# A down projection of five passes instead of six in the expert loops of a two-layer attention and mixture-of-experts kernel

## The chip, the cores and the metric

The kernel runs on one core of a Trainium2 chip. The metric is the device time of one execution in microseconds (us); the time of a kernel is the median of its timed runs. Besides, one execution of the kernel before was recorded by the hardware profiler, and every row below comes from it. The engines are PE (TensorE, the matrix engine; PEld is its weight load), DVE (VectorE), ACT (ScalarE), POOL (GpSimd) and SP (SyncE, which issues DMAs here).

## The reference

The input x has 2048 tokens of 256 elements. Four residual steps follow one another: a linear attention with gating, a mixture of experts (MoE) with 16 experts of which each token takes 6, a causal attention with 16 heads, and a second MoE with 16 experts, of which each token takes 4, and a shared expert. What the change touches is the experts' part of both MoE steps:

```
for e in range(E):                              # layer 0: K = 6 of 16
    g = h @ w_gate[e].T
    u = h @ w_up[e].T
    out = jax.nn.silu(g) * u @ w_down[e].T
    y = y + cw[:, e:e + 1].astype(x.dtype) * out
...
for e in range(E):                              # layer 1: K = 4 of 16
    a = _swiglu(xt @ expert_up_w[e].T)
    out = out + cw[:, e:e + 1] * (a @ expert_down_w[e].T)
```

The hidden width is 176 (HID), the model width 256 (D). The weights w_down are 176 x 256 for each expert, so the down projection contracts over 176 rows.

## The kernel before

Only the tokens that chose an expert are computed. The kernel writes the normalised tokens, sorted by expert, into a region in DRAM, and works through it in tiles of 128 tokens; a tile belongs to one expert. The program has 87 tiles for layer 0 and 79 for layer 1, the most that can be needed. The two expert loops lie at about 240 to 447 us and 673 to 853 us of the span.

Products are made in fp32r with each operand split into a high and a low part. `three` (L1407) issues the three matmuls of such a product: high by high, high by low, low by high. The weights of an expert lie side by side in `experts_hi` and in `experts_lo` (in the profile, `arena`), 608 KB each: the up projection, then the down projection. Both are loaded in advance; their split into high and low parts is done in quarters of an expert, the high part by ACT (`experts_high`, L812) and the low part by DVE (`experts_low`, L1226). Some of the quarters are split before a loop (20 in layer 0, 12 in layer 1), and the rest during its first 16 iterations, three or four quarters per tile. This stretch is called the split stage below, and the tiles behind it the steady stage.

All engines run the same tile loop with an order written by hand, a few tiles apart. In iteration i:

- PE (`expert_tiles`, L1650) transposes the rows xg of tile i+1 (L1659, two matmuls), makes the up projection of tile i (six matmuls of 352 columns, L1409 to L1411), transposes h of tile i-1 (L1684, two matmuls, each 88 of its 176 columns), and makes the down projection of tile i-2: two times `three`, over 88 rows of h each, so six matmuls of 256 columns.
- ACT (L856) copies the high part xTe_hi of tile i+1 (L862), splits its piece of the weights (L812), takes silu of tile i (L867), copies the high part hTe_hi of tile i-1's transposed h (L874), and scales the result of tile i-2 into ys (L882). There are four ys buffers (YS = 4, L69), so ys of tile j waits until the scatter of tile j-4 has landed.
- DVE (L1265) makes the low part xTe_lo of tile i+1 (L1271), the low part of the weights' piece (L1226), the product he of tile i (silu times up, L1282) and the low part hTe_lo of tile i-1 (L1288).
- POOL (`add_results`, L646) issues for each tile an indirect DMA that adds the 128 rows of ys into the sums in DRAM (L660; `sums` in layer 0, `last` in layer 1 in the profile). It waits for ys of the tile (`ey_evac`) and for the landing of the scatter three tiles back, and at the first tiles of an expert also for that of two tiles back, by a number that is read from a table (`landed`), because two experts may add to the same row of the sums. In layer 0 it does four small steps of a norm (`norm_scale`) ahead of the scatter of tile 26.
- SP (`load_rows`, L449) loads the rows xg of a tile and its two columns of meta (row address and weight), four tiles ahead.

Behind layer 0's loop, SP loads the sums when all scatters have landed (`all_scattered`); behind layer 1's, the last loads (L559) wait for the count of scatters of tiles that hold tokens.

## Time and profile before

| | us |
|---|---|
| median of three timed runs | 874.99 |
| lowest and highest of them | 871.06, 878.69 |
| the profiled execution, its own time | 879.8 |
| its span in the profile | 878.0 |
| busy in the span: PE, DVE, ACT, POOL | 748.2, 515.3, 438.1, 524.2 |
| granted clock of PE, mean | 0.923 |

The busy times are of the whole span. A matmul counts as busy until its modelled end, so that a PE which is busy all the time can still be slowed by what feeds it. In rows of the timeline, the first two numbers are the start and the duration of an instruction in us; behind the line come the operation, what it writes and reads, and in brackets the time that the engine sat idle before it and the last signal that came in that time.

### The profile page before, as it was taken

Reading aid. Unit: us, or ns where it says so; the run is one execution under the profiler, and the core shown is the slowest. Engines: PE = TensorE matmul, PEld = TensorE weight load, DVE = VectorE, ACT = ScalarE, POOL = GpSimd, SP = SyncE. Lnnn points to the kernel's source line nnn. Section 1 sums busy time; section 2 is a strip of 40 time slices with the busy share of each in tenths; the row PEclk is TensorE's granted clock in tenths of the full one; section 3 lists DMA queues with packets and bytes.
Section 4 is the critical chain, followed back from the end, with each engine's and each line's share of the span. In section 5 each row is a group of like instructions: output and inputs, shape, how many; then the busy total and the mean of one; then the engine's idle time right before and its main releaser. Section 6 shows DMA issues by size and latency. Waiting matters only on the chain. (4 is left out here: it accounts for less than half of the span.)

```text
span 878.0 us, 19858 instructions
## 1 busy us (share of the span) xinstructions
PE 748.2 (85%) x5085; PEld 631.1 (72%) x5085; DVE 515.3 (59%) x1371; ACT 438.1 (50%) x1058; POOL 524.2 (60%) x496
## 2 busy tenths in 40 slices
PE   5986779999699999999878787949877989999980
PEld 2665658878588999999724544537766889999980
DVE  5374746799486555554346568544657865555541
ACT  3144456555387666665433345324325866666640
POOL 3086627778356777676534345376771656767753
PEclk9998869999899999999977889857999999999995
DMA  9800027898467888988666734127864768887787
GB/s 298 268 1 25 25 82 265 299 313 295 168 103 106 125 168 124 171 126 151 104 184 245 271 138 144 63 94 281 350 247 138 114 93 124 130 124 121 126 162 225
DMA packets 118952, 144.68 MB, mean 165 GB/s; under 512 B 34976, under 2 KB 102176, under 8 KB 116640
## 3 DMA queue, kind: packets, MB, share of 16 engines
q1 hardware_dynamic: 88416, 101.59, 37.6%
q0 software_dynamic: 30432, 41.83, 26.9%
q8 instruction: 50, 0.82, 0.4%
q14 instruction: 54, 0.44, 0.2%
HBM read 91.07 MB, written 57.31 MB: 169 GB/s over the span
## 5 line engine op out<-in xcount | busy, mean ns | idle before, releaser
L660 POOL DMA_INDIRECT sums<-ys,meta x87 | 134.9, 1551 | 81.3 <-ACT ys L882 51.0
L660 POOL DMA_INDIRECT last<-ys,meta x79 | 124.4, 1574 | 80.8 <-ACT ys L882 47.2
L636 POOL DMA_INDIRECT region<-row_buf,place_idx x136 | 141.9, 1043 | 41.1 <-issue 40.7
L1409 PE MATMUL psum<-experts_hi,xTe_hi 128*128 x332 | 123.3, 371 | 9.8 <-issue 4.9
L1271 DVE TENSOR_TENSOR xTe_lo<-psum,xTe_hi 128x256 fp32r<-128x256 f32 x166 | 70.3, 423 | 101.7 <-ACT xTe_hi L862 101.0
L882 ACT ACTIVATE ys<-psum,meta 128x256 f32<-128x256 f32 x166 | 78.8, 474 | 69.3 <-PE psum L1411 54.0
L1409 PE MATMUL psum<-experts_hi,hTe_hi 88*128 x332 | 107.7, 324 | 0.2
L1411 PE MATMUL psum<-experts_hi,xTe_lo 128*128 x332 | 107.8, 325 | 0.0
L1410 PE MATMUL psum<-arena,xTe_hi 128*128 x332 | 107.6, 324 | 0.0
L1411 PE MATMUL psum<-experts_hi,hTe_lo 88*128 x332 | 93.9, 283 | 0.0
L1410 PE MATMUL psum<-arena,hTe_hi 88*128 x332 | 93.3, 281 | 0.0
L867 ACT ACTIVATE work<-psum 128x176 f32<-128x176 f32 x166 | 52.8, 318 | 74.2 <-PE psum L1411 71.3
L1282 DVE TENSOR_TENSOR work<-work,psum 128x176 f32<-128x176 f32 x166 | 55.8, 336 | 53.3 <-ACT work L867 52.8
L1409 PEld LDWEIGHTS psum<-experts_hi,xTe_hi 128*128 128x128 f32 x332 | 62.8, 189 | 18.8 <-issue 16.9
L1659 PE MATMUL psum<-ident,xg 128*128 128x128 f32 x332 | 64.6, 276 | 7.5 <-DMA meta<-region 7.5
L1288 DVE TENSOR_TENSOR hTe_lo<-psum,hTe_hi 88x256 fp32r<-88x256 f32 x166 | 69.6, 419 | 2.2 <-ACT hTe_hi L874 2.1
L862 ACT CAST xTe_hi<-psum 128x256 fp32r<-128x256 f32 x166 | 60.5, 364 | 11.4 <-PE psum L1659 9.6
L690 POOL TENSOR_TENSOR work<-work,smax 128x1024 f32<-128x1024 f32 x16 | 30.5, 1908 | 56.2 <-DVE smax L1321 56.2
L1409 PEld LDWEIGHTS psum<-experts_hi,hTe_hi 88*128 88x128 f32 x332 | 62.7, 189 | 1.8 <-issue 1.6
L1684 PE MATMUL psum<-ident,work 128*88 128x128 f32 x332 | 63.4, 272 | 0.3 <-DVE work L1282 0.2
L1410 PEld LDWEIGHTS psum<-arena,xTe_hi 128*128 128x128 f32 x332 | 63.4, 191 | 0.0
L1411 PEld LDWEIGHTS psum<-experts_hi,xTe_lo 128*128 128x128 f32 x332 | 63.1, 190 | 0.0
(276 smaller groups left out, 1827.5 us busy)
## 6 DMA issues: line engine op xcount, KB each, us to landing
xg<-region SPq DMA_DIRECT2D x166, 128.0 KB
arena<-in_wexp SPq DMA_DIRECT2D x32, 608.0 KB, 5.5
arena<-in_keys SPq DMA_DIRECT2D x13, 1024.0 KB, 5.0
w_raw<-in_w SPq DMA_DIRECT2D x25, 384.0 KB, 5.1
region<-xn SPq DMA_DIRECT2D x32, 144.0 KB, 1.8
arena<-in_vals SPq DMA_DIRECT2D x3, 1088.0 KB, 8.5
meta<-region SPq DMA_DIRECT2D x166, 1.0 KB
last<-in_pad SPq DMA_DIRECT2D x1, 2176.0 KB, 17.0
```

Of the source, the lines that this page charges most:

```text
L636: pool.indirect_dma_start(region_d[layer], bass.IndirectOffsetOnAxis(ap=place_idx[:, t, k:k + 1], axis=0), row_buf[:, t, :], None).then_in ...
L660: pool.indirect_dma_start(by_parity[layer], bass.IndirectOffsetOnAxis(ap=meta[:, i % META, 0:1].bitcast(U32), axis=0), ys[:, i % YS, :], N ...
L862: act.copy(xTe_hi[:, (i + 1) % 2], bank[(i + 1) % 2][:, 0:D]).then_inc(xt_hi, 1)
L882: act.activation(ys[:, j % YS], bank[6 + j % 2][:, 0:D], ACT.Copy, scale=meta[:, j % META, 1:2]).then_inc(ey_evac, 1)
L1271: dve.tensor_tensor(xTe_lo[:, (i + 1) % 2], bank[(i + 1) % 2][:, 0:D], xTe_hi[:, (i + 1) % 2].bitcast(F32), ALU.subtract).then_inc(xt_evac, 1)
L1282: dve.tensor_tensor(he[:, i % 2], sge[:, i % 2], bank[2 + i % 2][:, HID:2 * HID], ALU.mult).then_inc(eh_ready, 1)
L1288: dve.tensor_tensor(hTe_lo[0:HALF_HID, j % 2], bank[4 + j % 2][0:HALF_HID, 0:D], hTe_hi[0:HALF_HID, j % 2].bitcast(F32), ALU.subtract).the ...
L1409: pe.matmul(out, a[0], b[0], start=start, stop=False)
L1410: pe.matmul(out, a[0], b[1], start=False, stop=False)
L1411: return pe.matmul(out, a[1], b[0], start=False, stop=stop)
L1659: last = pe.transpose(bank[t % 2][:, P * k:P * (k + 1)], xg[:, t % XG, P * k:P * (k + 1)], ident[:])
L1684: last = pe.transpose(bank[4 + j % 2][0:HALF_HID, P * k:P * (k + 1)], he[:, j % 2, HALF_HID * k:HALF_HID * (k + 1)], ident[:])
```

## The change

The 176 rows of h are no longer split into two halves of 88. The first 128 are one body; the other 48 are the tail. The product he becomes 256 columns wide: 128 of body, 48 of tail, 16 zeros, the same 48 of tail again, and 16 zeros. The two transposes are 128 wide, and the transposed tail lies on rows 0 to 47 and again on rows 64 to 111. ACT copies all of it as the high part; DVE then writes the low part of the body into hTe_lo, and the low part of the tail over rows 64 to 111 of hTe_hi. The weights of the tail are laid out twice in DRAM, at rows 0 and 64. One matmul over 112 rows (`rest`, high weights) then adds high by high and low by high of the tail, and one over 48 rows high by low. The zeros are written once for each layer by a memset. The bytes of weights loaded don't change.

```diff
--- before.py
+++ after.py
@@ -58,7 +58,8 @@
 RAW = 4
 PREP_FROM = 7
 ROUTE_FROM = 7
-HALF_HID = HID // 2
+TAIL_HID = HID - P
+TWICE = P // 2 + TAIL_HID
 WEXP = DK * 2 * HID + 2 * D
 REGION = TOK + P
 DUMMY = E * REGION
@@ -159,7 +160,8 @@
 
         vt, gate, gate_g, gate_b, yn, wy, wyT = (pair_of(2 * D * n, D) for n in range(7))
         sg, sgc, h = (pair_of(2 * BLK * n, BLK) for n in range(3))
-        sge, he = (pair_of(8 * D + 2 * HID * n, HID) for n in range(2))
+        sge, he = pair_of(8 * D, HID), pair_of(8 * D + 2 * HID, D)
+        he_quarters = he.rearrange("p s (a n) -> p s a n", n=P // 2)
         table_at = [6 * BLK]
 
         def table(width):
@@ -871,7 +873,7 @@
                         j = i - 1
                         act.wait_ge(eht_done, j + 1)
                         at_least(act, ey_done, j - 1)
-                        act.copy(hTe_hi[0:HALF_HID, j % 2], bank[4 + j % 2][0:HALF_HID, 0:D]).then_inc(eht_hi, 1)
+                        act.copy(hTe_hi[:, j % 2], bank[4 + j % 2][:, 0:D]).then_inc(eht_hi, 1)
                     if layer == 0 and i == last:
                         queries(0)
                     if i >= first + 2:
@@ -1264,6 +1266,8 @@
 
             def expert_tiles(layer):
                 first, last = FIRST[layer], FIRST[layer] + TILES[layer]
+                dve.wait_ge(h_lo_ready, ALL_STEPS if layer else STEPS)
+                dve.memset(he_quarters[:, :, 2:4, TAIL_HID:], 0.0)
                 for i in range(first - 1, last + 1):
                     if i + 1 < last:
                         dve.wait_ge(xt_hi, i + 2)
@@ -1279,14 +1283,20 @@
                     if first <= i < last:
                         dve.wait_ge(esilu_ready, i + 1)
                         at_least(dve, eht_done, i - 1)
-                        dve.tensor_tensor(he[:, i % 2], sge[:, i % 2], bank[2 + i % 2][:, HID:2 * HID],
+                        dve.tensor_tensor(he[:, i % 2, 0:P], sge[:, i % 2, 0:P], bank[2 + i % 2][:, HID:HID + P], ALU.mult)
+                        dve.tensor_tensor(he_quarters[:, i % 2, 2:4, 0:TAIL_HID],
+                                          sge[:, i % 2, P:HID].unsqueeze(1).broadcast_to([P, 2, TAIL_HID]),
+                                          bank[2 + i % 2][:, HID + P:2 * HID].unsqueeze(1).broadcast_to([P, 2, TAIL_HID]),
                                           ALU.mult).then_inc(eh_ready, 1)
                     if i >= first + 1:
                         j = i - 1
                         dve.wait_ge(eht_hi, j + 1)
                         at_least(dve, ey_done, j - 1)
-                        dve.tensor_tensor(hTe_lo[0:HALF_HID, j % 2], bank[4 + j % 2][0:HALF_HID, 0:D],
-                                          hTe_hi[0:HALF_HID, j % 2].bitcast(F32), ALU.subtract).then_inc(eht_evac, 1)
+                        dve.tensor_tensor(hTe_lo[:, j % 2, 0:P], bank[4 + j % 2][:, 0:P],
+                                          hTe_hi[:, j % 2, 0:P].bitcast(F32), ALU.subtract)
+                        again = hTe_hi[P // 2:TWICE, j % 2, P:D]
+                        dve.tensor_tensor(again, bank[4 + j % 2][P // 2:TWICE, P:D], again.bitcast(F32),
+                                          ALU.subtract).then_inc(eht_evac, 1)
 
             expert_tiles(0)
 
@@ -1681,8 +1691,8 @@
                         pe.wait_ge(eh_ready, j + 1)
                         at_least(pe, eht_evac, j - 1)
                         for k in range(2):
-                            last = pe.transpose(bank[4 + j % 2][0:HALF_HID, P * k:P * (k + 1)],
-                                                he[:, j % 2, HALF_HID * k:HALF_HID * (k + 1)], ident[:])
+                            last = pe.transpose(bank[4 + j % 2][:, P * k:P * (k + 1)],
+                                                he[:, j % 2, P * k:P * (k + 1)], ident[:])
                         last.then_inc(eht_done, 1)
                     if first <= i - 2:
                         j = i - 2
@@ -1690,14 +1700,14 @@
                         at_least(pe, ey_evac, j - 1)
                         if j == first:
                             pe.wait_ge(y_added, 1 + NBLK * layer)
-                        for k in range(2):
-                            part = slice(P * k, P * (k + 1))
-                            cols = bass.ds(at[j] + (2 * DK * HID + D * k), D)
-                            last = three(bank[6 + j % 2][:, 0:D],
-                                         (hTe_hi[0:HALF_HID, j % 2, part], hTe_lo[0:HALF_HID, j % 2, part]),
-                                         (experts_hi[layer][0:HALF_HID, cols], experts_lo[0:HALF_HID, cols]),
-                                         k == 0, k == 1)
-                        last.then_inc(ey_done, 1)
+                        out = bank[6 + j % 2][:, 0:D]
+                        body, rest = (bass.ds(at[j] + (2 * DK * HID + D * k), D) for k in range(2))
+                        three(out, (hTe_hi[:, j % 2, 0:P], hTe_lo[:, j % 2, 0:P]),
+                              (experts_hi[layer][:, body], experts_lo[:, body]), True, False)
+                        pe.matmul(out, hTe_hi[0:TWICE, j % 2, P:D], experts_hi[layer][0:TWICE, rest],
+                                  start=False, stop=False)
+                        pe.matmul(out, hTe_hi[0:TAIL_HID, j % 2, P:D], experts_lo[0:TAIL_HID, rest],
+                                  start=False, stop=True).then_inc(ey_done, 1)
 
             pe.wait_ge(ids_ready, 1)
             pe.wait_ge(silu_ready, STEPS)
@@ -1912,8 +1922,10 @@
 
     out = np.zeros((E, P, WEXP), np.float32)
     out[:, :, 0:2 * DK * HID] = up.reshape(E, 2 * HID, DK, P).transpose(0, 3, 2, 1).reshape(E, P, 2 * DK * HID)
-    out[:, 0:HALF_HID, 2 * DK * HID:] = down.reshape(E, D, 2, HALF_HID).transpose(0, 3, 2, 1) \
-        .reshape(E, HALF_HID, 2 * D)
+    down = down.transpose(0, 2, 1)
+    out[:, :, 2 * DK * HID:WEXP - D] = down[:, 0:P]
+    for first in (0, P // 2):
+        out[:, first:first + TAIL_HID, WEXP - D:] = down[:, P:]
     return out
```

PE's order for one tile of the steady stage: the transposes of h (`work`), the down projection (weights in `experts_hi_69` or `arena`, h in `hTe_hi` and `hTe_lo`) and the next tile's transposes of xg. Before:

```order
L1684 MATMUL psum<-ident,work 88x128 [waits eht_evac,eh_ready]
L1684 MATMUL psum<-ident,work 88x128
L1409 ISA [waits ey_evac,eht_evac]
L1409 MATMUL psum<-experts_hi_69,hTe_hi 128x256
L1410 REGISTER_ALU
L1410 MATMUL psum<-arena,hTe_hi 128x256
L1411 MATMUL psum<-experts_hi_69,hTe_lo 128x256
L1409 ISA
L1409 MATMUL psum<-experts_hi_69,hTe_hi 128x256
L1410 REGISTER_ALU
L1410 MATMUL psum<-arena,hTe_hi 128x256
L1411 MATMUL psum<-experts_hi_69,hTe_lo 128x256
```

And the same place with the change:

```order
L1694 MATMUL psum<-ident,work 128x128 [waits eht_evac,eh_ready]
L1694 MATMUL psum<-ident,work 128x128
L1419 ISA [waits ey_evac,eht_evac]
L1419 MATMUL psum<-experts_hi_69,hTe_hi 128x256
L1420 REGISTER_ALU
L1420 MATMUL psum<-arena,hTe_hi 128x256
L1421 MATMUL psum<-experts_hi_69,hTe_lo 128x256
L1707 ISA
L1707 MATMUL psum<-experts_hi_69,hTe_hi 128x256
L1709 REGISTER_ALU
L1709 MATMUL psum<-arena,hTe_hi 128x256
```

The second group of three matmuls has become two (L1707 and L1709), and the transposes are 128 wide.

DVE's order at the first tiles of layer 0, where the weights are still being split (`arena<-arena,experts_hi_69` is a piece of the split, `work<-work,psum` the product he). Before:

```order
L1282 TENSOR_TENSOR work<-work,psum 128x176 [waits esilu_ready]
L1271 TENSOR_TENSOR xTe_lo<-psum,xTe_hi 128x256 [waits eup_done,xt_hi]
L1226 TENSOR_TENSOR arena<-arena,experts_hi_69 128x912 [waits e_hi]
L1282 TENSOR_TENSOR work<-work,psum 128x176 [waits esilu_ready]
L1288 TENSOR_TENSOR hTe_lo<-psum,hTe_hi 88x256 [waits eht_hi]
```

And with the change, the same instructions and those between them that are new:

```order
L1286 TENSOR_TENSOR work<-work,psum 128x128 [waits esilu_ready]
L1287 TENSOR_TENSOR work<-work,psum 128x2x48
L1275 TENSOR_TENSOR xTe_lo<-psum,xTe_hi 128x256 [waits eup_done,xt_hi]
L1228 TENSOR_TENSOR arena<-arena,experts_hi_69 128x912 [waits e_hi]
L1286 TENSOR_TENSOR work<-work,psum 128x128 [waits esilu_ready]
L1287 TENSOR_TENSOR work<-work,psum 128x2x48
L1295 TENSOR_TENSOR hTe_lo<-psum,hTe_hi 128x128 [waits eht_hi]
L1298 TENSOR_TENSOR hTe_hi<-psum,hTe_hi 48x128
```

Each of the two steps on h is now two instructions, the second without a wait; the order among the steps is as before. The memset stands ahead of the loop's first instruction.

## Rows read from the trace of the kernel before

**Rows 1.** Windows: us, then busy us (instructions) of PE PEld DVE ACT POOL, PEclk, DMA, GB/s.

```profile
250.00:260.00 10.00, 9.77 (x70) 8.80 (x69) 8.22 (x17) 8.88 (x22) 6.95 (x5) 1.00 0.78 115
760.00:770.00 10.00, 10.00 (x77) 9.82 (x76) 5.16 (x15) 6.38 (x20) 7.58 (x6) 1.00 0.80 123
```

**Rows 2.** Page, part 5: the scatter-adds of layer 1.

```profile
L660 POOL DMA_INDIRECT last<-ys,meta x79 | 124.4, 1574 | 80.8 <-ACT ys L882 47.2
```

**Rows 3.** Lines L660, L882 up to 306.5, 385.5, 759, 846.8: count, ns min/median/max, starts.

```profile
L660 POOL DMA_INDIRECT sums<-ys,meta x26: 1558/1560/1617, 247.9 to 305.8; - x26
...
L882 ACT ACTIVATE ys<-psum,meta x26: 473/474/476, 246.6 to 304.8; 128x256 f32<-128x256 f32 x26
...
L660 POOL DMA_INDIRECT sums<-ys,meta x61: 1536/1544/1656, 247.9 to 382.4; - x61
...
L882 ACT ACTIVATE ys<-psum,meta x63: 473/475/477, 246.6 to 384.7; 128x256 f32<-128x256 f32 x63
...
L660 POOL DMA_INDIRECT last<-ys,meta x32: 1558/1560/1615, 682.4 to 756.7; - x32
...
L882 ACT ACTIVATE ys<-psum,meta x34: 473/474/476, 681.1 to 758.6; 128x256 f32<-128x256 f32 x34
...
L660 POOL DMA_INDIRECT last<-ys,meta x73: 1558/1560/1615, 682.4 to 845.7; - x73
...
L882 ACT ACTIVATE ys<-psum,meta x75: 473/474/476, 681.1 to 846.6; 128x256 f32<-128x256 f32 x75
```

**Rows 4.** POOL's timeline, layer 1: start, us, what, idle before it.

```profile
748.28 1.56 POOL L660 DMA_INDIRECT last<-ys,meta  x1 [0.30 <-DMA last<-ys,meta]
751.08 1.56 POOL L660 DMA_INDIRECT last<-ys,meta  x1 [1.24 <-DMA meta<-region]
752.94 1.56 POOL L660 DMA_INDIRECT last<-ys,meta  x1 [0.31 <-DMA meta<-region]
```

**Rows 5.** Waits of POOL, 714 to 846 us: total us, times, longest us.

```profile
POOL last L660 <- DMA meta<-region: 15.9, 15, 3.2
```

**Rows 6.** SP's timeline: the first of the last loads.

```profile
847.25 0.39 SPq L559 DMA_DIRECT2D arena<-last  x1
```

**Rows 7.** PE's timeline, one tile of the steady stage of layer 1.

```profile
749.73 0.38 PE L1659 MATMUL psum<-ident,xg 128*128 128x128 f32 x2
749.87 0.41 PE L1409 MATMUL psum<-experts_hi,xTe_hi 128*128 x1
...
750.91 0.38 PE L1684 MATMUL psum<-ident,work 128*88 128x128 f32 x2
751.05 0.37 PE L1409 MATMUL psum<-experts_hi,hTe_hi 88*128 x1
751.25 0.28 PE L1410 MATMUL psum<-arena,hTe_hi 88*128 x1
751.37 0.28 PE L1411 MATMUL psum<-experts_hi,hTe_lo 88*128 x1
...
751.85 0.39 PE L1659 MATMUL psum<-ident,xg 128*128 128x128 f32 x2
```

**Rows 8.** DVE's timeline, three tiles of layer 0's split stage.

```profile
250.91 1.11 DVE L1226 TENSOR_TENSOR arena<-arena,experts_hi 128x912 fp32r<-128x912 f32 x1 [0.50 <-ACT experts_hi L812]
251.94 0.33 DVE L1282 TENSOR_TENSOR work<-work,psum 128x176 f32<-128x176 f32 x1
252.19 0.41 DVE L1288 TENSOR_TENSOR hTe_lo<-psum,hTe_hi 88x256 fp32r<-88x256 f32 x1
252.52 0.41 DVE L1271 TENSOR_TENSOR xTe_lo<-psum,xTe_hi 128x256 fp32r<-128x256 f32 x1
253.02 1.11 DVE L1226 TENSOR_TENSOR arena<-arena,experts_hi 128x912 fp32r<-128x912 f32 x1
...
255.21 0.79 DVE L1226 TENSOR_TENSOR arena<-arena,experts_hi 128x608 fp32r<-128x608 f32 x1 [0.17 <-ACT experts_hi L812]
...
258.02 1.11 DVE L1226 TENSOR_TENSOR arena<-arena,experts_hi 128x912 fp32r<-128x912 f32 x1 [0.50 <-ACT experts_hi L812]
```

## The prediction

> **What bounds the kernel now.** I read the windows first, because the mean over the program hides its stages. In a steady window of the expert loop PE is busy 10.00 of 10 us at a granted clock of 1.00, with DVE at 5.16 and POOL at 7.58; in a window of the first tiles, where the experts' weights are still being split, DVE is at 8.22 and ACT at 8.88 beside a PE at 9.77 [rows 1]. By that view alone PE is the bound of the steady stage, and a change that takes a pass from PE should pay in full.
>
> Then I looked at what stands behind PE: POOL's scatter-adds, which put each tile's rows into the sums. In layer 1 their group shows 1574 ns of one, and 80.8 us of idle time in front of them [rows 2]. Whether that idle time is slack or not decides this case. The page names ACT's ys as what ended most of it, but it names the last signal that it sees, so I counted instead. Up to 306.5 us in layer 0 there are 26 ys and 26 scatters, the last of them 1.0 us after the start of its ys: POOL follows PE there. By 385.5 us 63 ys stand against 61 scatters, and in layer 1 it is 34 against 32 at 759 us and 75 against 73 at 846.8 us [rows 3]. In these stretches the scatter that starts next belongs to a tile whose ys has been ready for one or two tile periods. ACT can't be what it waits for. Its own timeline shows what it does instead: a scatter takes 1.56 us and the next starts 0.30 later when nothing holds it, that is every 1.86 us (751.08 to 752.94), but about once per expert the interval is 2.80 (748.28 to 751.08), with 1.24 of idle time [rows 4]. The code tells why: at the first tiles of an expert POOL waits until the scatter two tiles back has landed, because two experts may add into the same row. In the waits of layer 1 the name on the longest sum, meta, is that of a load which lands far ahead of the scatter (15.9 us over 15 times) [rows 5]; I read these as the landings.
>
> So the chain of scatters has a pace of its own: 41 scatters from 756.7 to 845.7 us are 89.0/41 = 2.17 us each, while ys over the same tiles come every (846.6 - 758.6)/41 = 2.15 [rows 3]. The two paces agree so closely, and the distance stays at two tiles, that one of them follows the other, or they are equal by chance; since POOL is never out of work, a faster PE has nothing to give it. And the end goes by POOL: the last loads are issued by SP at 847.25 [rows 6], when the count of scatters in layer 1 is reached, and the 73rd started at 845.7 and takes 1.56. Layer 0 ends likewise, since the sums are loaded only after all scatters have landed.
>
> **The change part by part.**
> PE, down projection. The passes of 256 columns are 0.12 us apart (751.25 to 751.37), and the transposes of xg, 128 wide, take as long to the next instruction as those of h, 88 wide (749.73 to 749.87 and 750.91 to 751.05, both 0.14) [rows 7]. Each tile loses one pass: 0.12 us; the wider transposes cost nothing, and neither does a pass over 112 rows in place of 88, if rows are free. Over 166 tiles PE has 166 x 0.12 = 19.9 us less to do. A tile period is 749.73 to 751.85, 2.12 us [rows 7], so the tiles could come every 2.00.
>
> What of it lies on the path: the tiles whose scatters wait for ys. In layer 0 these are the steady tiles from 15 to 25, 11 x 0.12 = -1.3 us; behind them POOL is late already. From tile 26 of layer 0 and about tile 14 of layer 1 on, the gain is idle time: PE and ACT run ahead until the four buffers of ys are full, and then ACT waits for a landing and PE for ACT. Nothing is faster: 0. The bounds here are 0 and the whole 0.12 per tile (rival A).
>
> DVE. The product that makes h was one instruction and is now two (128 columns, and 48 columns written twice, 96), and the low part of h's transpose was one of 256 columns and is now two of 128 columns, the second on 48 rows at partition 64. In the split stage, 256 columns take 0.41 us and 176 take 0.33, a slope of 0.08/80 = 1.0 ns per column and 0.15 fixed; started behind another instruction without a wait, each costs some 0.08 less (251.94 to 252.19 is 0.25 and 252.19 to 252.52 is 0.33) [rows 8]. That 88 rows and 128 rows both take 0.41 says that rows are free. So 128 columns are 0.28 alone and 0.20 behind another, 96 columns 0.25 and 0.17. The product goes from 0.25 to 0.37, the low part from 0.33 to 0.40: +0.19 us of DVE per tile. If the two instructions around partition 64 don't overlap, +0.35; if none of the four overlaps, (0.53 + 0.56) - 0.58 = +0.51.
> In the steady windows DVE has 4.8 of 10 us idle, or about 1 us per tile, and this is hidden. In the split stage, DVE runs from 250.91 to 255.04 with hardly a gap, and then waits for ACT, 0.17 at 255.21 and 0.50 at 258.02 [rows 8]: only some of the added time shows. The chain of that stage, from 250.91 to 258.02 over three tiles, is one piece of the split, the product, the low part, then PE's up and down projection, ys, xTe_hi and the next high piece on ACT. It has one product and one low part in it, +0.19 to +0.35, of which 0.12 comes back from the shorter down projection and perhaps 0.1 more because the first half of the product and the wait between its halves cost less than a whole dispatch. I take +0.1 per three tiles; 30 such tiles (15 in each layer) give +1.0 us. The ends are 30 x -0.12 = -3.6, if only PE counts there, and 30 x 0.51 = +15, if DVE does and nothing overlaps.
> A rule of the Trainium skill speaks against the change here: VectorE: DVE Perf Modes, section "Two Vector instructions with no wait between them", says that a Vector instruction whose operands begin in another group of 32 partitions than those of the one ahead is held until everything earlier has finished. By it the low part at partition 64 and the instruction behind it lose the 0.08 of overlap each, which is the +0.35 and not the +0.19: the sum would be +1.7 us, not +0.1, with 0.16 more in each of ten times three tiles. No row of before has such a pair.
>
> The memsets, one per layer, write 64 columns: 0.15 + 0.06 = 0.21 us each, and wait for the last low part of the shared experts' h, on which the first tiles wait in any case. I take +0.4 for both; between 0, behind ACT's xTe_hi, and 0.6.
>
> ACT. The high part of h's transpose goes over 128 rows, not 88, at the same 256 columns. By DVE's rows: 0. If rows cost in proportion, 0.41 x 40/88 = 0.19 per tile, on an ACT that is 6.38 of 10 busy in the steady stage (hidden) and 8.88 in the split stage (within the +15 above). Weights: the same bytes in the same DMAs, so SP's queue and the transfers don't change. No semaphore wait is added but the memset's.
>
> Sum: -1.3 + 1.0 + 0.4 = +0.1 us on the profiled execution of 879.8 us. This one is 4.8 above the median of the runs, 874.99, so the same sum on the median is **875.0 us**: no change.
>
> **The rivals.**
> A: PE is the path after all. For it: PE busy 10.00 of 10 [rows 1], and the paces of PE and POOL that differ by 0.02 us only. Perhaps POOL's long waits shorten when the tiles come earlier, as the landings would, if PE's own reads and the loads behind it set them. Then all steady tiles gain, 72 in layer 0 (15 to 86) and 58 in layer 1 (15 to 72): 130 x 0.12 = -15.6 us, 875 - 15.6 + 1.4 = 861. Against it: the counts of rows 3, in which POOL is two tiles late throughout.
> B: DVE becomes the bound of the split stage. Where DVE has no gap, from 250.91 to 255.04, its added time stands in the tile period. It decides if DVE's work per tile, now 253.02 to 255.21 = 2.19 us with its waits, passes what the loop through ACT and PE takes with the shorter down projection. At +0.35 for each of 30 tiles: +10.5, with the rest of the sum (-1.3 + 0.4) 875 + 9.6 = 885 us, slower. For it: DVE and ACT above 8 of 10 there; against it: the waits for ACT at 250.91, 255.21 and 258.02 (0.50, 0.17 and 0.50) [rows 8], in which some of it goes.
> The Trainium skill's rule on held instructions (VectorE: DVE Perf Modes, the section named above) would make +0.35 the price.
> C: the change doesn't do what it says: the 112-row pass or the one behind it takes longer than 0.12, or 128-wide weights load no faster than a pass. Then PE's gain is gone, and the time is 875 + 1.3 = 876 us.
>
> **How the numbers follow.** Forecast (POOL's chain holds) 0.67, A 0.17, B 0.11, C 0.05. A measurement of this kernel can tell about 1% from no change, 8.7 us, so the bounds are 866 and 884. A lies mostly below (0.15) and the forecast's lower tail adds 0.02: faster 0.17. B lies half above (0.06), and the upper tail of the forecast, where the split stage takes half its upper end, adds 0.03: slower 0.09. The rest is the same, 0.74. The forecast's own range is 875 - 6 to 875 + 7 (the split stage from -3.6 to half of +15, and the spread of the runs). For 8 in 10 it is widened to the sides of A and B: 863 to 883.
>
> **What would show it.** In the profile of the changed kernel: five down passes 0.12 apart and a tile period that can fall to 2.00; in the steady windows PE below 10.00 of 10, about 9.4, with waits in front of it; scatters still every 1.86 and 2.8, a mean of 2.1 to 2.2 per tile, with ys three to four tiles ahead of the scatters, and waits of ACT for a landing. The memset 0.2 us. In the split stage DVE at 0.37 and 0.40 to 0.56 for the two pairs and tile periods within 0.1 of before. The prediction is wrong if the mean interval of the scatters falls to 2.05 or less, which is A, or if the first 15 tiles of the layers take 5 us longer each, which is B.

## The result, and the profile after

The changed kernel takes 895.0 us (median of four runs, 890.59 to 897.52) against 876.43 us of the kernel before on the same chip (four runs): a ratio of 1.0246, interval 1.0202 to 1.0289. It is slower by about 20 us, and above the range of the prediction. The profiled execution took 897.36 us with a span of 895.5. From its page, the span, the engines' busy times and the last pass of the down projection (count, busy us, mean ns of one, idle time before it):

```profile
span 895.5 us, 19841 instructions
...
PE 770.3 (86%) x4900; PEld 626.5 (70%) x4919; DVE 559.6 (62%) x1705; ACT 441.0 (49%) x1058; POOL 523.5 (58%) x496
...
L1709 PE MATMUL psum<-arena,hTe_hi 48*128 x166 | 63.6, 383 | 0.0
```

There are 185 fewer records of matmuls than in the kernel before (166 are the passes saved; the rest is missing from the record), and yet PE is busy for 770.3 us where it was busy for 748.2. A window of the steady stage, with the columns of [rows 1]:

```profile
760.00:770.00 10.00, 10.00 (x65) 8.75 (x65) 6.00 (x23) 5.78 (x18) 6.45 (x5) 1.00 0.69 111
```

PE is still busy 10.00 of 10 at a granted clock of 1.00, but with 65 matmuls recorded in place of 77. So the profile names no wait of PE; its instructions stand further apart. Where, its timeline shows, in the same part of a tile as [rows 7]:

```profile
761.49 0.36 PE L1419 MATMUL psum<-experts_hi,hTe_hi 128*128 x1
...
761.81 0.28 PE L1421 MATMUL psum<-experts_hi,hTe_lo 128*128 x1
761.92 0.28 PE L1707 MATMUL psum<-experts_hi,hTe_hi 112*128 x1
762.14 0.38 PE L1709 MATMUL psum<-arena,hTe_hi 48*128 x1
762.45 0.44 PE L1669 MATMUL psum<-ident,xg 128*128 128x128 f32 x2
762.64 0.41 PE L1419 MATMUL psum<-experts_hi,xTe_hi 128*128 x1
```

The passes of the body stand as those before, and the 112-row pass starts 0.11 behind them (761.81 to 761.92). But the 48-row pass starts 0.22 behind the 112-row pass (761.92 to 762.14), the transposes start 0.31 behind the 48-row pass (762.14 to 762.45), and from there to the up projection it is 0.19, where it was 0.14. From the first pass to the transposes the five passes take 0.96 us; the six took 0.80 (751.05 to 751.85 in [rows 7]). The weight loads of the same place say what happens:

```profile
761.81 0.19 PEld L1707 LDWEIGHTS psum<-experts_hi,hTe_hi 112*128 112x128 f32 x1
762.14 0.18 PEld L1709 LDWEIGHTS psum<-arena,hTe_hi 48*128 48x128 f32 x1
762.45 0.20 PEld L1669 LDWEIGHTS psum<-ident,xg 128*128 128x128 f32 x2
```

The load for the 48-row pass doesn't start 0.12 behind the load ahead of it, while the pass ahead is running, as the others do, but 0.33 behind it, when that pass is nearly through; and the transposes' load again starts only 0.31 behind. For these two steps the load is not hidden behind the pass ahead: the pass starts with its own load (both at 762.14), and so do the transposes (both at 762.45).

A tile now takes 2.33 us. The counts of scatters and of ys, as in [rows 3], and a piece of POOL's timeline, as in [rows 4]:

```profile
L662 POOL DMA_INDIRECT last<-ys,meta x72: 1559/1561/1616, 686.9 to 859.1; - x72
...
L884 ACT ACTIVATE ys<-psum,meta x72: 474/476/477, 685.6 to 858.2; 128x256 f32<-128x256 f32 x72
```

```profile
751.64 1.56 POOL L662 DMA_INDIRECT last<-ys,meta  x1 [0.78 <-ACT ys L884]
753.98 1.56 POOL L662 DMA_INDIRECT last<-ys,meta  x1 [0.77 <-ACT ys L884]
```

Scatters and ys now have the same count, and scatters start every 2.33 us with 0.77 of idle time that ends with ys. POOL, which was two tiles late before, follows PE. DVE's timeline in the split stage, to be laid beside [rows 8]:

```profile
251.65 1.11 DVE L1228 TENSOR_TENSOR arena<-arena,experts_hi 128x912 fp32r<-128x912 f32 x1 [0.24 <-ACT experts_hi L814]
252.68 0.28 DVE L1286 TENSOR_TENSOR work<-work,psum 128x128 f32<-128x128 f32 x1
252.88 0.25 DVE L1287 TENSOR_TENSOR work<-work,psum 128x96 f32<-128x96 f32 x1
253.04 0.28 DVE L1295 TENSOR_TENSOR hTe_lo<-psum,hTe_hi 128x128 fp32r<-128x128 f32 x1
253.34 0.29 DVE L1298 TENSOR_TENSOR hTe_hi<-psum,hTe_hi 48x128 fp32r<-48x128 f32 x1
253.66 0.42 DVE L1275 TENSOR_TENSOR xTe_lo<-psum,xTe_hi 128x256 fp32r<-128x256 f32 x1
254.00 1.10 DVE L1228 TENSOR_TENSOR arena<-arena,experts_hi 128x912 fp32r<-128x912 f32 x1
```

The product's two halves are 0.20 and 0.16 to the next instruction. The low part's are 0.30 and 0.32, although they take 0.28 and 0.29: the instruction at partition 64 starts when the one ahead has ended, and so does the one behind it. A stretch without a gap, from one piece of the split to the next, is now 2.35 us (251.65 to 254.00) where it was 2.11 (250.91 to 253.02); the product and the low part take 0.40 more, and the step behind them (xTe_lo) 0.16 less (0.50 from 252.52 before, 0.34 from 253.66 now).

### The profile page after: what moved, and what is told of

It is laid out like the page before. It is cut to its first block and busy times, and to the rows that moved or that the text cites. A ratio compares the mean times of both kernels' runs of the same rounds, so it can differ in the third digit from the quotient of the medians.

```text
span 895.5 us, 19841 instructions
## 1 busy us (share of the span) xinstructions
PE 770.3 (86%) x4900; PEld 626.5 (70%) x4919; DVE 559.6 (62%) x1705; ACT 441.0 (49%) x1058; POOL 523.5 (58%) x496
## 5 line engine op out<-in xcount | busy, mean ns | idle before, releaser
L1286 DVE TENSOR_TENSOR work<-work,psum 128x128 f32<-128x128 f32 x166 | 47.6, 287 | 65.8 <-ACT work L869 65.8
L1669 PE MATMUL psum<-ident,xg 128*128 128x128 f32 x332 | 73.2, 303 | 6.8 <-DMA meta<-region 6.8
L1694 PE MATMUL psum<-ident,work 128*128 128x128 f32 x332 | 63.4, 272 | 0.9 <-DVE work L1287 0.9
L1709 PE MATMUL psum<-arena,hTe_hi 48*128 x166 | 63.6, 383 | 0.0
L876 ACT CAST hTe_hi<-psum 128x256 fp32r<-128x256 f32 x166 | 62.0, 374 | 1.1 <-PE psum L1694 0.9
L1419 PE MATMUL psum<-experts_hi,hTe_hi 128*128 x166 | 61.0, 367 | 0.6 <-DVE hTe_hi L1298 0.2
L1669 PEld LDWEIGHTS psum<-ident,xg 128*128 128x128 f32 x332 | 34.1, 143 | 28.0 <-issue 6.6
L1228 DVE TENSOR_TENSOR arena<-arena,experts_hi 128x912 fp32r<-128x912 f32 (+2 forms) x45 | 47.5, 1057 | 7.1 <-ACT experts_hi L814 6.5
```

The lines of the kernel that those rows point to most:

```text
L876: act.copy(hTe_hi[:, j % 2], bank[4 + j % 2][:, 0:D]).then_inc(eht_hi, 1)
L1419: pe.matmul(out, a[0], b[0], start=start, stop=False)
L1669: last = pe.transpose(bank[t % 2][:, P * k:P * (k + 1)], xg[:, t % XG, P * k:P * (k + 1)], ident[:])
L1694: last = pe.transpose(bank[4 + j % 2][:, P * k:P * (k + 1)], he[:, j % 2, P * k:P * (k + 1)], ident[:])
L1709: pe.matmul(out, hTe_hi[0:TAIL_HID, j % 2, P:D], experts_lo[0:TAIL_HID, rest], start=False, stop=True).then_inc(ey_done, 1)
```

## The experiments

Each tile ends with one ys, so the period of the steady stage is read as (last start - first start)/(count - 1) of ys between 725 and 808 us, in layer 1. For the kernel before and the changed kernel:

```profile
L882 ACT ACTIVATE ys<-psum,meta x38: 473/474/476, 726.1 to 805.9; 128x256 f32<-128x256 f32 x38
```

```profile
L884 ACT ACTIVATE ys<-psum,meta x36: 476/476/476, 725.2 to 806.9; 128x256 f32<-128x256 f32 x36
```

That is 79.8/37 = 2.157 us and 81.7/35 = 2.334 us per tile.

**One number back: the last pass on 112 rows** (e1_tail112). The theory that I formed from the trace, D, says that PE empties itself before and behind the low pass; the rivals are that any change of height costs (R), or that VectorE's added instructions do (V).

```diff
-                        pe.matmul(out, hTe_hi[0:TAIL_HID, j % 2, P:D], experts_lo[0:TAIL_HID, rest],
+                        pe.matmul(out, hTe_hi[0:TWICE, j % 2, P:D], experts_lo[0:TWICE, rest],
```

> The changed kernel with one number different: the last pass of the down projection takes 112 rows instead of 48, so that it adds high by low and, with the second copy, low by low of the tail. Theory D (a pass of 64 rows or fewer makes PE empty itself before and behind it, which costs the 0.22 in front of the 48-row pass, the 0.31 behind it and 0.05 at the next transposes, in place of 0.12, 0.12 and 0.14 minus the usual overlap): the five passes stand 0.12 apart, the down projection takes 0.68 us from its first pass to the next transposes (0.96 in the changed kernel, 0.80 before), and PE could do a tile in 2.00 to 2.05 us. If the scatters then set the pace again, as the prediction had it, the time is 872 to 882 us, the same as before; if PE is the path, 858 to 866. Rival R (any change of height from pass to pass costs, or the 112-row pass does): about 895 us as the changed kernel, with 0.2 or more around the 112-row passes. Rival V (VectorE's added instructions are what made the changed kernel slower): about 895 us, with passes 0.12 apart and waits of PE for VectorE.

Measured: 876.26 us, median of 12 runs, against 872.5 of the kernel before (19 runs): a ratio of 1.0044, interval 1.0020 to 1.0067. Its PE, in the same part of a tile, and its ys:

```profile
762.06 0.36 PE L1419 MATMUL psum<-experts_hi,hTe_hi 128*128 x1
...
762.50 0.29 PE L1707 MATMUL psum<-experts_hi,hTe_hi 112*128 x1
762.62 0.29 PE L1709 MATMUL psum<-arena,hTe_hi 112*128 x1
762.74 0.39 PE L1669 MATMUL psum<-ident,xg 128*128 128x128 f32 x2
763.04 0.42 PE L1419 MATMUL psum<-experts_hi,xTe_hi 128*128 x1
```

```profile
L884 ACT ACTIVATE ys<-psum,meta x39: 473/475/478, 726.5 to 807.7; 128x256 f32<-128x256 f32 x39
```

From the second pass on, passes and transposes stand 0.12 apart, it is 0.68 from the first pass to the transposes, and the whole loss but some 4 us is gone. D holds so far; R and V fall, since 112 stands between heights of 128 here and all of VectorE's new instructions are in it. But there is a new gap: 0.30 from the transposes of xg to the up projection (762.74 to 763.04), where the profile names no wait, and a period of 81.2/38 = 2.137 us, not 2.00 to 2.05.

**The same pass in the kernel before** (e2_before48): its last pass on 48 rows, the rest as it was.

```diff
-                            last = three(bank[6 + j % 2][:, 0:D],
+                            rows = HALF_HID if k == 0 else 48
...
+                            last = pe.matmul(out, hTe_lo[0:rows, j % 2, part], experts_hi[layer][0:rows, cols],
+                                             start=False, stop=k == 1)
```

> The kernel before with the last of its six passes on 48 rows instead of 88; it leaves out rows 48 to 87 of the low part by high part in the second half. VectorE, ScalarE, the number of passes and the bytes are as before. Theory D: the pass starts 0.20 to 0.22 behind the one ahead of it, the next transposes 0.31 behind it, so a tile takes 2.12 + 0.3 = about 2.4 us, the scatters follow PE, and the time is 905 to 920 us. Rival V (VectorE's added instructions cost the time): 876 us, as before. Rival W (the waits come from the pass reading rows that VectorE has just overwritten in the high part): 876 us, since here it reads the low part as before.

Measured: 910.51 us, ratio 1.0446 (1.0407 to 1.0486).

```profile
761.27 0.27 PE L1700 MATMUL psum<-arena,hTe_hi 88*128 x1
761.48 0.38 PE L1702 MATMUL psum<-experts_hi,hTe_lo 48*128 x1
761.79 0.44 PE L1659 MATMUL psum<-ident,xg 128*128 128x128 f32 x2
761.98 0.41 PE L1409 MATMUL psum<-experts_hi,xTe_hi 128*128 x1
```

0.21 in front of the low pass, 0.31 behind it, 0.19 to the up projection: the same three numbers, with nothing of the change in the kernel. Its ys come every 2.45 us (33 from 727.6 to 806.0), which is 2.12 and 0.33. V falls for good, and so does W, by which the waits came from reading rows that VectorE had just overwritten.

**Where the border lies** (e3_tail65, e3_tail64): the last pass of the changed kernel on 65 and on 64 rows.

> The changed kernel with the last pass on 65 rows instead of 48; it adds high by low and the low by low of one row more. Theory D with its border between 64 and 65 rows: passes 0.12 apart as in tail112, ys every 2.13 to 2.18, about 876 us. Rival R (any pass lower than its neighbour costs, the more the lower): ys every 2.2 to 2.3, 885 to 895 us.

> The changed kernel with the last pass on 64 rows instead of 48; the rows added are zeros. Theory D: as the changed kernel, 0.22 in front of the pass and 0.31 behind it, ys every 2.33, about 895 us. Rival R: as with 65 rows.

Measured, one run each: 879.08 and 891.32 us. PE with 65 rows, behind a 112-row pass that starts at 761.69, and the ys of 65 rows, then of 64:

```profile
761.81 0.28 PE L1709 MATMUL psum<-arena,hTe_hi 65*128 x1
761.93 0.38 PE L1669 MATMUL psum<-ident,xg 128*128 128x128 f32 x2
```

```profile
L884 ACT ACTIVATE ys<-psum,meta x39: 473/475/477, 725.3 to 807.1; 128x256 f32<-128x256 f32 x39
```

```profile
L884 ACT ACTIVATE ys<-psum,meta x35: 473/473/473, 726.8 to 806.1; 128x256 f32<-128x256 f32 x35
```

81.8/38 = 2.153 against 79.3/34 = 2.332 us. One row decides. With 64 rows the pass again starts 0.21 behind the one ahead and the transposes 0.31 behind the pass, as with 48. With 65 rows both stand 0.12 apart, so the pass costs no more than any other; the period alone could not tell this, since something else holds it at 2.12 or more, as the next runs show.

**Half scatters** (e4_before_half_scatter, e5_tail112_half_scatter): is POOL's chain what set the pace before, and does the saved pass show without it?

```diff
-                    by_parity[layer], bass.IndirectOffsetOnAxis(ap=meta[:, i % META, 0:1].bitcast(U32), axis=0),
-                    ys[:, i % YS, :], None, compute_op=ALU.add,
+                    by_parity[layer], bass.IndirectOffsetOnAxis(ap=meta[0:64, i % META, 0:1].bitcast(U32), axis=0),
+                    ys[0:64, i % YS, :], None, compute_op=ALU.add,
```

> The kernel before with scatters of 64 rows instead of 128; it leaves out the adding of rows 64 to 127 of each tile. It takes POOL's chain off the path. If the chain of scatters was what set the pace before (2.15 to 2.17 us per tile), the steady tiles fall to PE's 2.12 and the time falls by 120 x 0.04 = 5 us plus what the ends of the loops gain, 865 to 872 us. If PE was the path all along: the steady tiles stay as they are, and the time falls by the ends alone, 1 to 5 us.

> The kernel of tail112 with scatters of 64 rows; it leaves out the adding of rows 64 to 127 of each tile. With POOL out of the way, the pass that is saved must show: steady tiles of 2.00 to 2.05 us and a time 120 to 130 x 0.08 to 0.12 = 10 to 16 us below that of the kernel before with half scatters. Rival (the loop through ScalarE and VectorE sets 2.12 us whatever PE does): no difference between the two.

Measured: 863.23 us (ratio 0.9905, 0.9870 to 0.9940) and 866.15 (0.9925, 0.9898 to 0.9953).

```profile
L882 ACT ACTIVATE ys<-psum,meta x39: 473/475/477, 726.0 to 806.9; 128x256 f32<-128x256 f32 x39
```

```profile
L884 ACT ACTIVATE ys<-psum,meta x39: 474/476/479, 726.3 to 807.0; 128x256 f32<-128x256 f32 x39
```

The first has the period expected, 80.9/38 = 2.129 us with POOL out of the way, and a time 2 us below its range. The second is a miss: 80.7/38 = 2.124 us, the pass saved is worth nothing in the steady stage even there. Something else takes 2.12 us per tile. In the trace of e5 the weight load in front of the up projection has an idle time of its own, and what it waits for is not another engine:

```profile
760.24 0.19 PEld L1419 LDWEIGHTS psum<-experts_hi,xTe_hi 128*128 128x128 f32 x1 [0.16 <-issue]
```

**The address load moved** (e6_tail112_early, e7_tail112_early_half_scatter). PE's sequencer reads for each tile the address of its expert's weights into a register, right in front of the up projection. The theory S was that this stands in the way.

```diff
-                        at[i] = pe.value_load(ids[0:1, 4 * c + 2:4 * c + 3], min_val=0, max_val=(E - 1) * WEXP)
+                        if i == first:
+                            address(i)
...
                         last.then_inc(eup_done, 1)
+                        if i + 1 < end:
+                            address(i + 1)
```

> The kernel of tail112, with the load of each tile's weight address into PE's registers moved: it stood ahead of the tile's up projection, and now stands one tile earlier, behind the six passes of the up projection before. Theory S: in tail112 and before, 1.20 us pass from the last up pass to the first weights of the next tile's up projection, because PE's sequencer goes through the register steps, the waits and the address load one after the other, and this, not the passes, sets 2.12 to 2.13 us per tile there. With the load moved to where PE has 0.9 us of passes in front of it, PE alone could do a tile in 2.00 to 2.03; POOL's scatters then set about 2.14 to 2.16 from tile 26 of layer 0 and tile 14 of layer 1 on, so the time gains 2 to 5 us on tail112 where POOL was not the bound: 868 to 874. Rival P (PE or the loop through ScalarE and VectorE is the path, and POOL keeps up): 860 to 865. Rival N (the address load is not what holds the up projection): 876 as tail112.

> The same with scatters of 64 rows; it leaves out the adding of rows 64 to 127 of each tile, and so takes POOL off the path. Theory S: ys come every 2.00 to 2.03 us in the steady stage instead of 2.125, and the time is 130 x 0.10 = 13 us, or at least 8, below that of tail112 with half scatters (866). Rival L (the loop transposes, xTe_hi, xTe_lo, up projection is what takes 2.12): no difference, ys every 2.12.

Measured: 870.86 us (ratio 0.9993, 0.9960 to 1.0026), and 858.47 with half scatters (two runs, 855.64 and 861.30). The ys of e7:

```profile
L884 ACT ACTIVATE ys<-psum,meta x39: 474/476/477, 725.3 to 805.9; 128x256 f32<-128x256 f32 x39
```

The times fell within or near what S expects, but the steady period didn't: 80.6/38 = 2.121 us. The gap only went from the up projection to the transposes of h, so S as I had put it falls. What the traces show as gained lies in the split stage: the first 16 ys of layer 0 take 35.5 us in e7 (245.7 to 281.2) and 36.7 in e5 (244.6 to 281.3). The steps of PE's sequencer (PEldq) in one tile of this kernel, for the load with its two checks:

```profile
L1666 PEldq TENSOR_LOAD <-work x2: 297/299/301, 759.5 to 761.6; - x2
...
L1666 PEldq FUSED_REGOPS  x1: 151/151/151, 759.8 to 759.8; - x1
...
L1666 PEldq SEQ_ASSERT  x1: 18/18/18, 760.0 to 760.0; - x1
```

From one load to the next it is 2.1 us (759.5 to 761.6). That alone says nothing, since there is one load per tile. But in between stand 14 more steps: two that compare the address with its bounds, eight register steps for the weights' addresses, four waits. In this tile every step starts 0.05 to 0.08 us behind the end of the one ahead, but for a single 0.13, and with 0.08 there too all 15 would still take 2.05 us (an estimate from these gaps). So the sequencer seems to be at work nearly all the time, wherever the load stands, while the windows show PE 10.00 of 10 busy.

**Two steps less** (e9_nocheck_half_scatter, e10_tail112_nocheck): the kernels of e7 and e6, with the address loaded without the comparison with its bounds.

```diff
-                    at[i] = pe.value_load(ids[0:1, 4 * c + 2:4 * c + 3], min_val=0, max_val=(E - 1) * WEXP)
+                    _, (at[i],) = nc.values_load_multi_w_load_instructions(
+                        ids[0:1, 4 * c + 2:4 * c + 3], engines=(mybir.EngineType.PE,),
+                        min_val=0, max_val=(E - 1) * WEXP, skip_runtime_bounds_check_because=OWN_TABLE)
```

> The kernel of tail112_early with scatters of 64 rows (it leaves out the adding of rows 64 to 127 of each tile), and without the two steps on PE's sequencer that compare each weight address with its bounds (a register step of 0.15 and an assertion; together 0.29 us from the load's end to the next step). Moving the load only moved the gap from the up projection to the transposes of h, at 2.125 us per tile as before. Theory Q: the sequencer's own work adds up to 2.105 us per tile there, whatever its order; without 0.29 of it the sequencer needs about 1.8, so PE's passes are the bound: ys every 2.00 to 2.03 us in the steady stage, and 850 us or less. Rival L (the loop through xTe_hi and xTe_lo takes 2.12): still 2.12, and 858.

> The same with whole scatters, nothing left out. If POOL's chain has a pace of its own, as the prediction had it, a PE that could do a tile in 2.00 finds scatters that start every 2.14 to 2.18 us from tile 26 of layer 0 and tile 14 of layer 1 on, and ACT waits for landings: 866 to 872, no faster than tail112_early. If the scatters follow PE: ys every 2.00, 857 to 860.

Measured: 849.56 us with half scatters (two runs; ratio 0.9726, 0.9655 to 0.9796), and 873.75 with whole ones (1.0008, 0.9973 to 1.0043), 2 us above the range expected. The ys of the first:

```profile
L884 ACT ACTIVATE ys<-psum,meta x42: 475/476/476, 725.9 to 807.9; 128x256 f32<-128x256 f32 x42
```

82.0/41 = 2.000 us: now, and only now, PE's passes are the bound, and the saved pass shows in full. The sequencer has gaps to spare, up to 0.25 us in one tile of e9, and rival L, a loop through ScalarE and VectorE that takes 2.12, falls, since only sequencer steps were taken out. With whole scatters nothing of the gain is left. The scatters between 725 and 815 us of the kernel before, of e10, and what ACT waits for in e10 (714 to 825 us; total us, times, longest us):

```profile
L660 POOL DMA_INDIRECT last<-ys,meta x42: 1558/1560/1580, 723.9 to 813.2; - x42
```

```profile
L662 POOL DMA_INDIRECT last<-ys,meta x42: 1558/1561/1580, 724.0 to 813.3; - x42
```

```profile
ACT ys L884 <- DMA last<-ys,meta: 15.6, 19, 2.1
```

Both have 42 scatters in 89.3 us, 2.178 us each, with a PE that needs 2.13 in the one and 2.00 in the other; and ACT in e10 waits for landings, 15.6 us in 19 waits. That is the prediction's main claim, shown for a PE that can do a tile in 2.00: POOL's chain doesn't let it. In the kernel before, ACT shows no such wait in this stretch: POOL was late there and set when the loop ended, but most tiles still came every 2.11 to 2.17.

**POOL's wait removed where it isn't needed** (e13_tail112_nocheck_landed, which is e10 with this change alone, and e14_before_landed). At an expert's first tile POOL waits for the scatter two tiles back. It has to only where the expert ahead has a single tile, since experts take turns between two sums. The table now says so.

```diff
-                chain(dve.tensor_tensor(lines[:, 3:4], row_at, valid_at, ALU.mult))
-                chain(dve.tensor_scalar(lines[:, 3:4], lines[:, 3:4], 0.0, 16.0, ALU.is_equal, ALU.mult))
+                chain(dve.tensor_scalar(held, tiles_upto, 2.0, number, ALU.add, ALU.is_le))
+                chain(dve.tensor_reduce(lines_odd, held, AX, ALU.add))
+                chain(dve.tensor_tensor(lines_odd, expert_at, lines_odd, ALU.subtract))
+                chain(dve.scalar_tensor_tensor(out=lines[:, 3:4], in0=valid_at, scalar=-10.0, in1=lines_odd,
+                                               op0=ALU.mult, op1=ALU.add))
+                chain(dve.tensor_scalar(lines[:, 3:4], lines[:, 3:4], -8.5, 16.0, ALU.is_ge, ALU.mult))
```

> The same, with the wait at an expert's first tile for the scatter two tiles back kept only where the expert ahead has a single tile, which is where the two scatters can hit the same row (experts take turns between two sums); three small VectorE steps per layer more in the tables. If those waits are what makes POOL's mean interval 2.15 and not 1.86, scatters then follow PE at 2.00 to 2.05 and the time is 855 to 862, the first clear gain on before. If the landings' bandwidth is the limit instead: as without it, 866 to 872.

> The kernel before with only the change to the waits of POOL. PE and its sequencer still need 2.105 to 2.13 per tile, so the scatters follow PE at 2.12 to 2.13 in place of 2.15 to 2.17: 862 to 868, about as with half scatters (863). The difference to the kernel with five passes of full height and the shorter sequencer is then what a pass is worth: 0.10 for each of some 130 steady tiles, 8 to 13 us.

Measured: 852.8 us (six runs; ratio 0.9777, 0.9729 to 0.9825) and 869.24 us (0.9957, 0.9925 to 0.9989). The scatters of e13, then of e14, between 725 and 815 us:

```profile
L662 POOL DMA_INDIRECT last<-ys,meta x45: 1558/1560/1562, 725.3 to 814.0; - x45
```

```profile
L660 POOL DMA_INDIRECT last<-ys,meta x43: 1558/1560/1561, 723.7 to 813.1; - x43
```

88.7/44 = 2.016 us and 89.4/42 = 2.129 us: the scatters follow PE in both in this stretch. e13 is faster than both kernels of this case, than the one before by 2.2% (1.8 to 2.7); its median is below the 855 to 862 expected. It leaves out no arithmetic, only the comparison of each address with its bounds. e14 missed its 862 to 868: by its ratio it gained 3.8 us (1.0 to 6.6). The two differ by 16.4 us, more than the 8 to 13 expected. This is not the worth of the pass alone, because e13 has the shorter sequencer too: 0.11 for each of 130 steady tiles is some 15 us (an estimate from the two periods), and in the split stage its first 16 ys take 34.7 us (248.0 to 282.7) and those of e14 36.2 (244.8 to 281.0).

## Why the prediction was wrong

**The step that failed** is the first term of the change: "Each tile loses one pass: 0.12 us; the wider transposes cost nothing, and neither does a pass over 112 rows in place of 88". The wider transposes and the 112 rows do cost nothing (e1). The pass over 48 rows was not priced at all: I took it for one more pass at 0.12, from passes of 88 and 128 rows, which were the only heights in the rows. Beyond such a pass it costs 0.10 in front (0.22 for 0.12), 0.19 behind (0.31 for 0.12) and 0.05 at the next up projection (0.19 for 0.14), 0.34 in all. So PE's tile is 2.00 + 0.34 = 2.34 us, measured 2.334, where the prediction had 2.00. The Trainium skill has the rule, in TensorEngine Tiling (Array Packing), section "Key Properties": to change the tiling mode drains TensorE, and its section "Available Configurations" lists modes of 128, of 64 and of 32 rows. The border between 64 and 65 rows and the weight loads that stop overlapping agree with it; that the pass runs in another mode is inferred, and what the runs show is the border and the price. I weighed a rule on VectorE against the change and not this one.

**Rival C named the place** ("the 112-row pass or the one behind it takes longer than 0.12"), but with a chance of 0.05 and a price that only gave the gain back, 876 us. Its lower bound was taken as its price: I did not ask what the pass costs if it stalls its neighbours too. Neither of the two signs named for being wrong came: the scatters' interval rose to 2.33 us and did not fall to 2.05, and the first tiles took 1.6 and 3.2 us longer (below), not 5.

**POOL's chain** was read rightly from the counts as a bound for a faster PE: it takes 2.17 to 2.18 us per tile in layer 1 before, it does not get faster with PE (e10), and its waits at the experts' first tiles are the reason (e10 against e13). But a slack of PE against POOL works one way only: POOL's pace hides a faster PE, and at 2.33 us PE was the slower one and decided.

That e1 is where the prediction put the whole change, 876.26 against 875.0, is in part luck. In e1 POOL is not late in layer 1; its idle time ends with ys:

```profile
751.01 1.56 POOL L662 DMA_INDIRECT last<-ys,meta  x1 [0.66 <-ACT ys L884]
753.31 1.56 POOL L662 DMA_INDIRECT last<-ys,meta  x1 [0.74 <-ACT ys L884]
```

Its steady tiles come every 2.137 us, and with POOL out of the way (e5) it is 2.124: the sequencer alone would have kept the saved pass from showing. Two bounds lay close together, and the prediction knew of one.

**PE's floor of 2.00 us** was wrong too, though nothing of the result hangs on it: with POOL out of the way PE stayed at 2.12 (e5), since its sequencer needs about that long. Rival A, 861 us with every steady tile at 2.00, could not have come true for this reason either. The 2.12 us of [rows 7], which I took for the sum of the passes, was the passes' sum and the sequencer's at once. That the sequencer's steps as a whole fill the period is inferred from their starts and from e9; what is shown is that two steps less give 2.000, where e7 with them has 2.121.

**Where the 17.6 us between the two profiled executions went.** In the split stage, the first 16 ys of layer 0 and 15 of layer 1, of the kernel before and of the changed one:

```profile
L882 ACT ACTIVATE ys<-psum,meta x16: 473/473/476, 246.6 to 283.0; 128x256 f32<-128x256 f32 x16
...
L882 ACT ACTIVATE ys<-psum,meta x15: 473/473/476, 681.1 to 717.5; 128x256 f32<-128x256 f32 x15
```

```profile
L884 ACT ACTIVATE ys<-psum,meta x16: 474/475/476, 247.3 to 285.3; 128x256 f32<-128x256 f32 x16
...
L884 ACT ACTIVATE ys<-psum,meta x15: 474/474/477, 685.6 to 725.2; 128x256 f32<-128x256 f32 x15
```

The changed kernel loses 38.0 - 36.4 = 1.6 us in layer 0 and 39.6 - 36.4 = 3.2 in layer 1. e1, without the low pass (248.2 to 285.3 and 676.5 to 713.7), loses 0.7 and 0.8 to the kernel before, so VectorE's part and what goes with it is about 1.5 us, where the prediction had 1.0, and 0.4 for the memsets (a memset takes 112 ns). Most of the rest is the steady stage of layer 1: some 58 tiles at 2.33 instead of 2.16 to 2.18 are 9 to 10 us. In layer 0 the loss is smaller: from the scatter of tile 15 to that of tile 86 the kernel before takes 162.9 us (284.1 to 447.0) and the changed one 165.4 (286.1 to 451.5), 2.29 and 2.33 per tile, since there the scatters of the kernel before were slower still. The ratio of e1 amounts to 3.8 us (1.7 to 5.8); what it has beyond the 1.5 is not settled.

**VectorE's hold.** The Trainium skill's rule (VectorE: DVE Perf Modes, section "Two Vector instructions with no wait between them") agrees with the trace of the changed kernel: 0.30 and 0.32 around the instruction at partition 64, against 0.20 for 128 columns without a change of partitions. DVE's work per tile grew by 0.11 for the product and 0.29 for the low part, 0.40 in place of the 0.35 priced, and hardly any of it is on the path. ScalarE's copy of 128 rows takes 374 ns where that of 88 took 368, next to nothing, as taken.

## What to carry to other kernels

A matmul's price is not that of its columns alone: look at its height beside its neighbours', and fill a low pass up with rows of zeros (to 65 or more here) or, as in e1, with rows that are laid out anyway, before you count a pass as saved. When one engine is 100% busy, count what its sequencer does per turn (address loads, checks, register steps, waits) and the pace of whoever takes its results: here passes, sequencer and scatters stood at 2.12, about 2.1 and 2.18 us, and only a kernel that eased all three (e13) got the pass back. And price a rival by what it can cost, not by the gain that it takes away.

## What the hardware showed that I had not expected

A pass of 48 or of 64 rows between higher ones costs 0.34 us more than another here, at a granted clock of 1.00, and is itself recorded as longer (379 to 383 ns against 283); one of 65 rows doesn't. PE's sequencer can be the bound while PE counts as 10.00 of 10 busy: two steps of 151 and 18 ns less brought a tile from 2.121 to 2.000 us (e7, e9).
